# Normalising the second group in two column halves, with the transposes behind each half

### Which function is being tuned?

```python
def xattn(q, k, v, Wq, Wk, Wv, Wo, bo, g):        # q = layernorm(x), k = v = ctx
    qh, kh, vh = ...                              # projections, 8 heads of 64
    qh = softmax(qh, axis=-2) * SCALE; kh = softmax(kh, axis=-1)
    context = einsum('bhdn,bhen->bhde', kh, vh)
    out = einsum('bhde,bhdn->bhen', context, qh).reshape(b, 512, -1)
    out = einsum('bcn,oc->bon', out, Wo) + bo[None, :, None]
    norm = maximum(sqrt(sum(out * out, axis=1, keepdims=True)), 1e-12)
    return out / norm * g * sqrt(64)

def ffn(h, gamma, beta, w1, b1, w3, b3):
    h = layernorm(h) * gamma + beta
    h = dyn_quant_linear(h, w1, b1)               # rows of h and of w rounded to int8 steps
    h = gelu(h)
    return dyn_quant_linear(h, w3, b3)

x = x + xattn(layernorm(x), ctx, ctx, ...)        # x: (32, 64, 512)
x = x + ffn(layernorm(x), ...)
```

### Which lines change?

The second group's normalisation becomes two instructions, of column blocks 0 and 1 and of blocks 2 and 3, each of which counts up `yn_v`. TensorE waits for each of them and transposes its two blocks behind it. The residual sum waits for both pairs, so the count that it waits for becomes 3. GpSimd's `b1s` has one more wait: for the second half of the normalisation. Group 0 is as before.

```diff
             def first_bias_scaled():
                 step("b1s")
                 pool.wait_ge(ffn_in, 16)
+                pool.wait_ge(yn_v, 3)
                 pool.wait_ge(rsw_a[0], 1)
                 pool.tensor_tensor(b1s, rsw[0], b1B[:, :], ALU.mult).then_inc(pool_done, 1)
...
+            def normalise_half(half):
+
+                k, js, ks = "n23", slice(2 * half, 2 * half + 2), slice(4 * half, 4 * half + 4)
+                dve.wait_ge(rs_done[k], rs_at(k, "y"))
+                rows = Y[1][:, js, :, :].rearrange("p j b c -> p (j b) c")
+                dve.scalar_tensor_tensor(rows, ry[k][:, ks].rearrange("p (k a) -> p k a", a=1).broadcast_to((P, NJ, C)), 1e12, rows,
+                                         ALU.min, ALU.mult).then_inc(yn_v, 1)
...
                     if name == "x1":
-                        dve.wait_ge(yT_t, g + 1)
+                        dve.wait_ge(yT_t, 1 + 2 * g)
...
-            normalise(1)
+            normalise_half(0)
+            normalise_half(1)
...
             def residual_transpose(g):
                 x_free(pe, "residual", g)
-                pe.wait_ge(yn_v, g + 1)
-                for j in range(NJ):
-                    last = pe.transpose(X[:, j * P:(j + 1) * P], Y[g][:, j, :, :].rearrange("p b c -> p (b c)"), ident[:, :])
-                last.then_inc(yT_t, 1)
+                for half in range(1 + g):
+                    pe.wait_ge(yn_v, 1 + g + half)
+                    for j in range(2 * half, NJ if g == 0 else 2 * half + 2):
+                        last = pe.transpose(X[:, j * P:(j + 1) * P], Y[g][:, j, :, :].rearrange("p b c -> p (b c)"), ident[:, :])
+                    last.then_inc(yT_t, 1)
```

### What did one profiled run look like?

How to read it: one execution, slowest core, us unless ns; L and a number is a source line. 1 busy time by engine, 2 the same in 40 slices (tenths; PEclk the granted TensorE clock), 3 DMA queues, 4 the chain that set the end, 5 groups by cost and what they waited for, 6 DMA issues and landing times.

```text
span 93.4 us, 1645 instructions; the slowest of 8 cores (92.2 to 93.4 us)
## 1 busy us (share of the span) xinstructions
PE 84.4 (90%) x517; PEld 54.6 (58%) x521; DVE 74.1 (79%) x211; ACT 57.3 (61%) x122; POOL 52.2 (56%) x72
## 2 busy tenths in 40 slices
PE   4977989999999999999999999999899979778960
PEld 1322555555785477887894576588698443345440
DVE  1158999997999899984899998898477968887680
ACT  2542189799757179734976993035739766987600
POOL 6889456069800089899879136099788150049200
PEclk9999999999999999999999999999999999999999
DMA  1899996000059980000000000000000000000005
GB/s 58 239 172 240 208 291 256 0 0 7 4 200 393 260 256 14 0 11 4 0 0 0 0 0 0 7 0 0 0 0 4 0 0 0 7 0 0 0 36 189
DMA packets 2810, 6.66 MB, mean 71 GB/s; under 512 B 498, under 2 KB 1138, under 8 KB 2418
## 3 DMA queue, kind: packets, MB, share of 16 engines
q1 hardware_dynamic: 2370, 5.91, 23.0%
q10 hardware_dynamic: 432, 0.66, 2.2%
HBM read 6.04 MB, written 0.52 MB: 70 GB/s over the span
## 4 chain that ended last, share of the span: by engine, by line
PE 54%; DVE 23%; DMA 6%; ACT 5%; POOL 4%; issue 4%; SPq 1%; DVEq 0%; POOLq 0%
PE U L1144 14%; PE G L1114 12%; DMA x_rows<-x 6%; PE A L1059 6%; PE B L1097 3%; PE B L1101 3%; PE B L1098 3%; PE B L1100 3%; DVE nmk L748 3%; PE G L1126 2%; DVE x_rows L888 2%; DVE V L782 1%; DVE nmq L750 1%; POOL qS L302 1%; POOL cS L287 1%
## 5 line engine op out<-in xcount | busy, mean ns | idle before, releaser
L1144 PEld LDWEIGHTS U<-Mblk,Eq 128*128 128x128 f32 x112 | 14.2, 190 | 2.9 <-issue 1.3
L1144 PE MATMUL U<-Mblk,Eq 128*128 128x130 f32 x112 | 15.4, 280 | 0.3 <-issue 0.3
L1114 PE MATMUL G<-Ek,cT 128*65 128x512 f32 x32 | 15.5, 592 | 0.0
L477 ACT ACTIVATE Ek<-B 128x512 f32<-128x512 f32 x16 | 8.9, 593 | 4.5 <-PE B L1098 4.3
L750 DVE TENSOR_REDUCE nmq<-A 128x8 bf16<-128x512 f32 x16 | 10.4, 681 | 0.8 <-PE A L1059 0.7
L477 ACT ACTIVATE Eq<-B 128x512 f32<-128x512 f32 x16 | 8.8, 593 | 3.1 <-PE B L1101 3.1
L748 DVE TENSOR_REDUCE nmk<-A 128x1 bf16<-128x512 f32 x16 | 10.4, 674 | 0.1
L782 DVE TENSOR_TENSOR V<-U,rs 128x512 f32<-128x512 f32 x14 | 9.7, 690 | 0.5
L309 POOL TENSOR_TENSOR t<-V 128x512 f32<-128x512 f32 x6 | 7.7, 1276 | 4.2 <-DVE V L782 4.0
L1251 PE MATMUL G<-warm 128*128 128x512 bf16 x27 | 8.6, 459 | 1.3 <-DVE magic L893 1.3
L296 POOL TENSOR_SCALAR qn<-x_rows,ry_p,nmr 64x512 f32<-64x512 f32 x3 | 2.3, 761 | 11.0 <-DVE nmr L740 7.1
(11 more groups left out here) (177 smaller groups left out, 196.1 us busy)
## 6 DMA issues: line engine op xcount, KB each, us to landing
fw_raw<-w SPq DMA_DIRECT2D x1, 1024.0 KB, 7.3
c_rows<-w SPq DMA_DIRECT2D x1, 1024.0 KB, 4.7
ffn_rows<-rowsB SPq DMA_DIRECT2D x1, 1024.0 KB, 10.3
c_rows<-c SPq DMA_DIRECT2D x4, 128.0 KB, 5.6
x_rows<-x SPq DMA_DIRECT2D x4, 128.0 KB, 5.8
xr<-xg SPq DMA_DIRECT2D x2, 256.0 KB, 5.6
cT<-ctxT SPq DMA_DIRECT2D x1, 390.0 KB, 5.6
wk_raw<-wk ACTq DMA_DIRECT2D x1, 256.0 KB, 3.1
```

The lines of the kernel that those rows point to most:

```text
L477: act.activation(dst, B[n % 2][:, :], ACT.Exp).then_inc(exp_a, 1)
L1114: last = pe.matmul(G[0:KK, :], cT[:, b, j, :], Ek[b % 2][:, j, :], start=j == 0, stop=j == NJ - 1)
L1144: last = pe.matmul(bank[:, q * UW:q * UW + MW], Eq[b][:, q, j * P:(j + 1) * P], Mblk[b % 2][:, q, :], start=True, stop=True)
```

### How long did it take before?

| | before |
|---|---|
| time, median of 3 (range) | 94.96 us (94.86 to 95.32) |
| time of the profiled execution | 95.12 us |
| its span, slowest core (all cores) | 93.4 us (92.2 to 93.4) |
| busy: PE, DVE, ACT, POOL | 90%, 79%, 61%, 56% |
| granted TensorE clock, all cores | 0.995 to 1.0 |

### What was predicted before the run?

VectorE was taken to set the pace near the kernel's end; 0.31 us hidden less 0.19 to 0.25 for the cut gave a gain of 0.06 to 0.12 us. Forecast 94.85 us, range 94.5 to 95.25.

### Faster or slower?

Run time stayed within half a per cent, down by 0.26%.

| | before | after |
|---|---|---|
| time, median (range), both timed together | 95.22 us (94.86 to 97.43) | 94.91 us (94.35 to 95.28) |
| ratio to before, 95% interval | | 0.9974 (0.9962 to 0.9986) |
| time of the profiled execution | 95.12 us | 94.76 us |
| its span, slowest core (all cores) | 93.4 us (92.2 to 93.4) | 93.0 us (92.4 to 93.0) |
| granted TensorE clock, all cores | 0.995 to 1.0 | 0.994 to 1.0 |

The kernel became faster by 0.26%, which is 0.25 us of 95.22 (0.13 to 0.36 by the interval). That is within half a per cent, and clear of the noise. The two medians differ by 0.31 us, but the ratio is not their quotient.

What follows compares the result with a forecast made beforehand.

Steps and rivals of the forecast that it cites:

- The stretch is on the path that ends last: Near the kernel's end, VectorE's second-group normalisation, 0.81 us wait for transposes and residual sum lie on the last-ending path.
- Two of the four transposes are hidden, 0.31 us: Second group: first two transposes hide behind the normalisation's second half, taking 0.31 us of 0.63 off the path.
- The price of a second VectorE instruction, 0.19 to 0.25 us: Second group's normalisation cut in two on VectorE: 0.44 to 0.47 us each, 0.88 to 0.94 in place of 0.69.
- The gain, 0.06 to 0.12 us, and the time, 94.85 us: Gain at the residual sum's start, carried by VectorE to the stores; about 0.1 per cent of 95 us.
- The later GpSimd product is still in time: GpSimd's bias row, now starting near 76.4 us, ends near 77.7 to 77.8, before TensorE reads it at 78.20.
- The delayed product stretches VectorE's residual sum: Residual sum and next pass, 0.75 us each, stretched a quarter, product late: near 95.5 us; slower by over 0.5%, chance 0.06.
- GpSimd's overlap may have cost the normalisation something: If GpSimd's bias row slowed VectorE's normalisation by overlap, the second half gains that too; no size given.

### Why the time fell, and by more than predicted

The change cut the second group's normalisation on VectorE into two instructions and let TensorE transpose the first two of four column blocks after the first of them; it also made a GpSimd product wait for the second. The main cause of the measured gain: half of the transposes went behind the second half of the normalisation. With both halves kept but all four transposes held until the second was done, the way from the start of the normalisation to the start of the residual sum was 1.57 us; with the first two transposes let go after the first half it was 1.29. The overlap is thus worth 0.28 us, the cut costs 0.07, and the difference, 0.21 us, is what the trace shows on that way (1.51 to 1.30 us). It is most of the 0.25 us (0.13 to 0.36) by which the time fell.

Point by point:

- **The stretch is on the path that ends last.** Right. From the residual sum to the issue of the last store it took 13.98 us before and after, so the 0.21 us was carried to the end whole.
- **Two of the four transposes are hidden, 0.31 us.** Nearly right. The measured worth is 0.28 us. The four matmul records span 0.68 us where they spanned 0.63, because the last two wait for the second half, which ends at 76.18 us; with all four held until the second half was done it was 0.63 us again.
- **The price of a second VectorE instruction, 0.19 to 0.25 us.** This is the term that was mis-sized: it measured 0.07 us, about a third. The prediction added up two durations of 0.44 to 0.47 us. The pair took 0.76 us in place of 0.88 to 0.94. Of the miss, 0.08 us is that the second instruction began before the record of the first had ended (0.34 us after its start); the rest is that each lasted 0.42 us. The source of the estimate, a mean of 0.468 us for additions of 128x256 with both inputs in SBUF, was the mean of two unlike instructions, and the longer one ran beside GpSimd (core 2 before):

```profile
71.07 0.73 POOL L321 TENSOR_TENSOR t<-V 128x256 f32<-128x256 f32 x1
...
71.56 0.51 DVE L793 TENSOR_TENSOR hsum<-V 128x256 f32<-128x256 f32 x1
...
72.71 0.43 DVE L793 TENSOR_TENSOR hsum<-V 128x256 f32<-128x256 f32 x1
```

  The profile before had shown that neighbours overlap. Two instructions at L888 of 0.484 us each spanned 0.92 us and not 0.97, and two at L877 with a mean of 0.346 us spanned 0.61 and not 0.69 (timeline of core 2 before):

```profile
81.92 0.75 DVE L888 SCALAR_TENSOR_TENSOR x_rows<-B,sc,swB 128x512 f32<-128x512 f32 x1
82.59 0.61 DVE L877 TENSOR_SCALAR z<-z,inv 128x256 f32<-128x256 f32 x2
...
84.97 0.92 DVE L888 SCALAR_TENSOR_TENSOR u<-A,sc,swB 128x256 f32<-128x256 f32 x2 [0.33 <-PE A L1237]
```

  It had not shown a price of 0.07 us. At L888, where one input is in PSUM, group 0 has the same operation in one instruction of 128x512. It took 0.75 us, so the pair of 0.92 cost 0.17 us more, close to what was forecast. That the place of the input makes this difference is not shown.
- **The gain, 0.06 to 0.12 us, and the time, 94.85 us.** The direction was right and the time, 94.91 us, lay in the range of 94.5 to 95.25. The size of the gain was too small: 0.21 us by the trace, nearly twice the upper end. That the time came within 0.06 us is in part luck: the forecast started from a median of 94.96 us, and in the larger set of runs the kernel before had 95.22, which made up for the gain that was missing. The prediction also called its gain hardly more than the runs before differ; it was far less, as those three runs lay 0.46 us apart (94.86 to 95.32).
- **The later GpSimd product is still in time.** Right. It started at 76.41 and ended at 77.68 us, and TensorE's bias matmul, the reader, started at 77.99, so 0.31 us was left.
- **The delayed product stretches VectorE's residual sum.** This was the way to a slower kernel, and it did not come. With the product beside its whole length, the sum took 0.75 us as before. The pass behind it, which the prediction also saw overlapped, began at 77.70 us, when the product was over (77.68), and took 0.75 us too.
- **GpSimd's overlap may have cost the normalisation something.** It had not. With GpSimd's wait alone added to the kernel before, the normalisation stayed at 0.69 us and the time at 95.06 us against 95.14 (ratio 1.0003, 0.9982 to 1.0024). With the wait taken out of the changed kernel, the two halves stayed at 0.76 us and the way to the sum at 1.29 us.

The measured price of the cut has a counterpart in the Trainium skill, Vector Engine (DVE) Microarchitecture Reference, section "Measured stream behaviour on trn2": a VectorE instruction costs about 75 ns beside its columns once the queue overlaps. The trace agrees for the normalisation, with 0.07 us. For the pair with an input in PSUM it does not: there the measured 0.17 us decides.

What stays open: whether the timed gain is a little more than 0.21 us, which the interval of 0.13 to 0.36 us does not say, and why a second instruction cost 0.07 us in the normalisation and 0.17 us at L888.

### What carries over to other kernels?

Where one engine makes a tile and another only then consumes it, cutting the producer's instruction in two can hide half of the consumer behind the second half. Price the cut by what a pair of neighbouring instructions of the same kind, with their inputs in the same memory, spans in the timeline against one long instruction (here 0.76 against 0.69 us), not by the sum of single durations. Here the cut cost 0.07 us and 0.28 us came back for it; at a price of 0.17 us, as the pair at L888 had, I estimate that 0.11 us would be left. A wait that keeps another engine out of the way is to be tried alone, in a kernel of its own: here it made GpSimd's own instruction shorter (1.27 us against 1.40) and gave the kernel nothing that its time (ratio 1.0003, 0.9982 to 1.0024) or the distance shows.

### What did the hardware show that was not expected?

Where GpSimd's product began inside VectorE's normalisation, GpSimd alone paid for the overlap. Its 128x512 product took 1.27 us with the normalisation out of the way, 1.40 us when it started 0.27 us before the end of the one long normalisation (75.84 against 76.11 us), and 1.46 us in the changed kernel without GpSimd's wait, where it started 0.33 us before the end of the second half (75.00 against 75.33 us). VectorE's durations, 0.69 and 0.76 us, did not move. The Trainium skill, SBUF — State Buffer, section "Who interferes with whom", says that a VectorE instruction with two SBUF inputs contends with a GpSimd instruction that reads SBUF. Its section "Summary: rules for kernel authors" says that the one that issues second is blocked fully until the other is done. The trace agrees on who waits. On how long, the measurement decides: the product grew by 0.13 and 0.19 us, about half of the overlaps of 0.27 and 0.33 us, if the recorded starts on GpSimd are taken as they stand.

VectorE may be the one that pays when it starts later. In the kernel before, an addition of 128x256 that began at 71.56 us, 0.24 us before a GpSimd addition on the same tile V ended (71.07 to 71.80), took 0.51 us, and the same addition at 72.71, with only a short overlap with GpSimd, took 0.43. It was 0.51 against 0.42 to 0.43 us on all eight cores. The longer one also began before the record of the reciprocal in front of it had ended, and no run here takes the GpSimd addition away, so the cause is not shown.

GpSimd also started its product late behind the semaphore: the second half ended at 76.18 us and the product began at 76.41, 0.23 us later, whereas TensorE began 0.15 us after the first half's end (75.84 to 75.99).
